# A transformer layer with routed experts on one core: both phases' ends reworked, PSUM banks dealt anew in phase 2

### What does this kernel compute?

```python
xn = layernorm(x)                                  # x: 8 x 1024 x 256
out = x + attention(xn, w_qkv, w_o) + ffn(xn, ...)

def attention(x, w_qkv, w_o):                      # 16 heads of 16
    q, k, v = split(x @ w_qkv)
    scores = where(causal, q k^T / sqrt(256), -1e30)
    return (softmax(scores) @ v) @ w_o

def ffn(x, rw1, rb1, rw2, rb2, ew1, eb1, ew2, eb2):   # 8 experts, 2 per token, 1024 rows each
    logits = relu(x @ rw1 + rb1) @ rw2 + rb2
    vals, ids = top_k(logits, 2);  probs = softmax(vals)
    pos = running count of the tokens of each expert     # kept if below 1024
    disp[ids, pos] = x
    h = relu(disp @ ew1 + eb1);  eo = h @ ew2 + eb2
    return sum over the 2 experts of eo[ids, pos] * probs
```

### What does the change do?

The tiles of SBUF are laid out in another order, and the barrier goes. S1 of unit 0 is spread over blocks 6 to 13, three pairs of tiles in each, in the banks of the transposes (`bT`); the first loads of phase 2 are issued within phase 1. The last block's `places` comes behind the first S2 and S1 of unit 0, and unit 0 gets its FFN parts from slot 35 on (`P` is its chunk's transposes). AV has one bank for both halves of the queries and S2 three; the transposes of the maxima (M0, M1) are uses of the FFN ring. A part is not started within two slots of the end of the part two before it. The first batch has no W parts, the last unit no S1. At the end, W2 and W3 are copied to a tile of exponentials, and the last four stores wait for the last scattered rows only.

```diff
-        USES = []
-        for g in range(NG):
-            USES += [(g, "H0", "A"), (g, "H1", "A"), (g, "H2", "A"), (g, "H3", "A")]
-            USES += [(g, k, "A") for k in WO_AT[g]]
-            USES += [(g, "S0", "D"), (g, "T", "D"), (g, "S1", "D")]
+        def parts_of(u):
+            b, g = u // NG, u % NG
+            wo = WO_AT[g] if b else []
+            nxt = ["T"] if u + 1 < U else []
+            top = ["M0"] if u + 1 < U else []
+            if u == 0:
+                return ["M1", "M0", "P", "H0", "H1", "H2", "H3", "S0", "T", "S1"]
+            return ["H0", "M1", "H1", "H2", "H3"] + wo + top + ["S0"] + nxt + ["S1"]
...
-        bS2 = banks[2:4]
-        bAV = banks[4:6]
+        bS2 = banks[2:5]
+        bAV = banks[5]
...
-        M_AT = {"M1": 1, "M0": 25}
+        FFN0 = 35
...
+                    if done == 0 and slot < NS * HG - 1:
+                        if k >= 2 and slot < ends[parts[k - 2]] + 2 or parts[k] == "M0" and slot < 18:
+                            late += room
+                            break
...
+        EARLY = list(range(6, 14))
+        def early_chunks(n, pair):
+            return [6 * EARLY.index(n) + 2 * pair + i for i in range(2)] if n in EARLY else []
...
+                if n == 3:
...
+                    for g in range(2):
+                        load_stack(ks[g], 1, TERMS_K, 0, g, qk_ready[g])
+                        load_stack(qs[g], 0, TERMS_Q, 0, g, qk_ready[g])
...
+                    load_w1(0)
+                    load_v(0, 0, 0)
...
                 if n:
                     positions(n - 1)
+                early(n, 0)
...
                     statistics(n + 2, n % 2, n // 2 + 2)
+                early(n, 1)
                 dve.wait_ge(l_ready, n + 1)
                 nc.vector.tensor_copy(ltp[:, :], bL[:, :]).then_inc(lt_done, 1)
+                early(n, 2)
...
-            dve.drain().then_inc(phase, 1)
...
-            for s in range(NS):
-                for j in range(HG):
-                    s1_chunk(0, s, j, 0)
...
-            pe.wait_ge(phase, 5)
...
-                bank = bS2[j % 2]
+                bank = bS2[(4 * s + j) % 3]
...
-                        s1_chunk(u + 1, s, j, g1)
+                    if u + 1 < U:
+                        s1_chunk(u + 1, s, j, g1, bS1)
+                    if u == 0 and slot == 0:
+                        places(NB - 1)
...
-                act.wait_ge(added, add_done(B, r - 2) if r >= 2 else add_done(B, -1))
+                    if r < 2 or u < U:
+                        n = [i for i, (v, kk) in enumerate(ADDS) if kk in (f"W{r}", f"W{(r + 2) % 4}") and i < ADD[(u, k)]]
+                        act.wait_ge(added, add_done(n[-1]) if n else add_done(-1))
...
-                add_wo(B - 1, r, add_done(B, r - 1))
+                    if u == U:
+                        add_wo(B - 1, r, add_done(ADD[(U - 1, "S1")]))
```

More of the change, by code:

```diff
@@ L294, in f_full @@
-        def f_full(b, g, k):
-            return b * FU + USE[(g, k)] + 1
+        def parts_of(u):
[6 more added lines that the diff above has]
+            return ["H0", "M1", "H1", "H2", "H3"] + wo + top + ["S0"] + nxt + ["S1"]
+        USES = [(u, k) for u in range(U) for k in parts_of(u)] + [(U, f"W{r}") for r in range(4)]
@@ new lines, in layer_kernel, with by_act, f_end, f_full @@
+        USE = {uk: n for n, uk in enumerate(USES)}
+        def by_act(k):
+            return k[0] in "HW"
+        def f_end(n):
+            u, k = USES[n]
+            if k[0] == "M":
+                return mp_ready, 1 + 2 * u + (1 if k == "M1" else 2) + 1
+            mine = by_act(k)
+            count = sum(by_act(kk) == mine and kk[0] != "M" for _, kk in USES[:n + 1])
+            return (f_act, count) if mine else (f_dve, count)
+        def f_full(u, k):
+            return sum(kk[0] != "M" for _, kk in USES[:USE[(u, k)] + 1])
@@ L297, in layer_kernel, with chunk_use @@
+        def chunk_use(u):
+            return USE[(u - 1, "T")] if u else USE[(0, "P")]
         ringF = banks[6:8]
         bS1 = banks[0:2]
-        bS2 = banks[2:4]
-        bAV = banks[4:6]
[L302 to L312, removed]
+        bS2 = banks[2:5]
@@ L315, in layer_kernel, with f_bank, add_done @@
+        bAV = banks[5]
+        def f_bank(u, k):
+            return ringF[USE[(u, k)] % 2]
+        ADDS = [uk for uk in USES if uk[1][0] in "SW"]
+        ADD = {uk: n for n, uk in enumerate(ADDS)}
+        def add_done(n):
+            return 16 + 16 * (n + 1)
         STEP2 = [(0, k) for k in range(4)] + [(1, k) for k in range(8)]
@@ L334, in layer_kernel, with plan @@
         ATT0, ATT1 = 20, 4
-        M_AT = {"M1": 1, "M0": 25}
-        def plan(g):
-            parts = [k for gg, k, _ in USES if gg == g and not (g == NG - 1 and k == "S1")]
+        FFN0 = 35
+        def plan(u):
+            g = u % NG
+            parts = parts_of(u)
             total = sum(WORK[k[0]] for k in parts)
@@ L346, in plan @@
                 n2, n1, av = widths(slot)
+                if u == U - 1:
+                    n1 = 0
                 own.append((n2 + n1 + 4 * av) / 256)
-                vec = 0.5 + 2.9 * n1 / 256 + (4.5 if ATT0 <= slot < ATT0 + 4 or (g and ATT1 <= slot < ATT1 + 4) else 0)
+                vec = 0.5 + 2.9 * n1 / 256 + (4.5 if ATT0 <= slot < ATT0 + 4 or (u and ATT1 <= slot < ATT1 + 4) else 0)
                 others.append(max(vec, 0.8 + 2.2 * n2 / 256))
+            first = FFN0 if u == 0 else 0
+            if u == 0:
+                total -= WORK["P"] + 2 * WORK["M"]
             level = 0.0
             while True:
-                fill = [max(0, round(max(o, level) - w)) for o, w in zip(others, own)]
+                fill = [max(0, round(max(o, level) - w)) if slot >= first else 0
+                        for slot, (o, w) in enumerate(zip(others, own))]
                 if sum(fill) >= total:
@@ L499, in _ @@
[L499 to L506, removed]
+            for n in range(NB):
+                loads(n // 2, n % 2)
+                stores(n // 2, n % 2)
+                if n == 3:
+                    for k in range(4):
+                        sp.wait_ge(q_stored[k], 16 + 16 * 2)
+                    sp.wait_ge(v_stored, 16 + 64 * 2)
+                    sp.wait_ge(k_ones, 1)
+                    for g in range(2):
+                        load_stack(ks[g], 1, TERMS_K, 0, g, qk_ready[g])
+                        load_stack(qs[g], 0, TERMS_Q, 0, g, qk_ready[g])
+                    sp.wait_ge(rw1_lo, 1)
+                    load_w1(0)
+                    load_v(0, 0, 0)
+                if n == NB - 2:
+                    store_max(0, 0, 0)
@@ L507, in _ @@
+            for k in range(4):
+                sp.wait_ge(q_stored[k], 16 + 16 * NB)
+            sp.wait_ge(v_stored, 16 + 16 * 4 * NB)
+            sp.wait_ge(s_outx, 16 * B)
             for i in range(2):
                 sp.wait_ge(x_ready[i], 16 * B)
[L509 to L522, removed]
@@ new lines, in _ @@
+                if g == 1 and b + 1 < B:
+                    sp.wait_ge(w2_split, 4 * (b + 1))
+                    load_w1(b + 1)
+                pack(u, 0)
+                if u + 1 < U:
+                    store_max(u + 1, 0, (u + 1) % NG)
+                if g == NG - 1 and b + 1 < B:
+                    sp.wait_ge(w1_split, 4 * (b + 2))
+                    load_w2(b + 1)
+            pack(U - 1, 1)
+            sp.wait_ge(added, add_done(len(ADDS) - 1))
+            for i in range(4):
+                sp.wait_ge(qk_ready[i], 192 * B)
@@ L577, in _ @@
+            for i in range(2):
+                sp.wait_ge(v_ready[i], 16 * U // 2)
+                sp.wait_ge(xd_ready[i], 16 * U // 2)
+            sp.wait_ge(w2_ld, 16 * B)
+            sp.wait_ge(m_rows[0], 16 * MROWS * (U + 1))
             for c in range(2):
@@ L701, in add_wo, with part @@
                 pool.dma_start(outf.rearrange("(b k t p) c -> b k p t c", k=4, t=2, p=P)[b, r, :, :, :],
[L702 to L705 removed]
+                               wo_rows(b, r), accum_op=ALU.add).then_inc(added, 16)
+            def part(u, k):
                 if k[0] == "H":
@@ new lines, in _ @@
+            for n in range(NB):
+                if n + 2 < NB:
+                    inverse_deviation(n + 2)
+                for k in range(4):
+                    third(n, k)
+                if n == NB - 1:
+                    for i in range(4):
+                        low_w(0, i, w1_hi, w1_split, w1h, w1l)
+                pool.wait_ge(slot_ready, n + 1)
+                settled()
+                for k in range(2):
+                    scatter(n, k)
+            pool.wait_ge(added, 16)
@@ new lines, in _ @@
+            pool.wait_ge(s_outx, 16 * B)
+            for u in range(U):
+                b, g = u // NG, u % NG
+                for slot in range(NS * HG):
+                    if slot % HG == HG - 1 and slot // HG in DIAG:
+                        mask(u, slot // HG)
+                    for k in after(u, slot, "W", 1):
+                        part(u, k)
```

(159 more changed lines are left out.)

536 lines of the change are left out of this document (175 added, 361 removed).

### Where does the old version spend its time?

The page is one execution under the profiler, slowest core; times in us unless marked ns, Lnnn a source line. Parts: engine busy times, 40 slices in busy tenths (PEclk is TensorE's granted clock), DMA queues, the critical chain, the costliest instruction groups (busy, mean ns, idle before and its releaser), DMA issues. The chain is left out here.

```text
span 1833.6 us, 36070 instructions
## 1 busy us (share of the span) xinstructions
PE 1751.1 (95%) x12166; PEld 1105.4 (60%) x12166; DVE 1388.1 (76%) x4133; ACT 1162.8 (63%) x2435; POOL 837.7 (46%) x834
## 2 busy tenths in 40 slices
PE   4999999996999999999999999999999999999995
PEld 3777777771565565556655665565556556655653
DVE  5676666658788788878887887888788878878883
ACT  3455554551777777766667777777666667777772
POOL 5455555554443543353444345443534444454333
PEclk9999999995999999999999999999999999999997
DMA  9565555475455635445444546354454446463653
GB/s 306 182 201 162 172 162 171 151 173 147 68 102 82 113 65 104 73 91 100 71 89 79 111 78 113 69 105 74 91 95 76 78 77 114 73 115 67 111 83 55
DMA packets 162632, 203.88 MB, mean 111 GB/s; under 512 B 27195, under 2 KB 136387, under 8 KB 162320
## 3 DMA queue, kind: packets, MB, share of 16 engines
q1 hardware_dynamic: 137136, 178.69, 43.3%
q0 software_dynamic: 25312, 22.90, 8.2%
HBM read 118.84 MB, written 94.96 MB: 117 GB/s over the span
## 5 line engine op out<-in xcount | busy, mean ns | idle before, releaser
L861 ACT ACTIVATE pt<-bank 128x512 f32<-128x512 f32 (+3 forms) x1536 | 746.8, 494 | 390.2 <-PE bank L1369 362.4
L1131 DVE CUSTOM_DVE_ANT_0 bank<-bank,causal 128x128 f32<-128x128 f32 (+3 forms) x1056 | 519.3, 498 | 203.2 <-PE bank L1358 181.8
L1358 PE MATMUL bank<-ks,qs 96*128 96x512 bf16 (+3 forms) x1584 | 528.9, 334 | 23.3 <-DVE mxB L1131 8.8
L1369 PE MATMUL bank<-qs,ks 98*128 98x512 bf16 (+3 forms) x1536 | 518.1, 337 | 12.8 <-ACT pt L861 10.3
L1134 DVE TENSOR_REDUCE mxB<-bank 128x1 f32<-128x512 f32 x528 | 354.7, 688 | 53.7 <-PE bank L1358 48.7
L1369 PEld LDWEIGHTS bank<-qs,ks 98*128 98x128 bf16 x1536 | 148.6, 97 | 310.8 <-ACT pt L861 221.5
L687 POOL TENSOR_SCALAR_AFFINE_SELECT pt<-pt 128x512 f32<-128x512 f32 x256 | 167.4, 654 | 352.6 <-ACT pt L861 351.4
L1390 PE MATMUL bank<-pt,vh 128*32 128x512 f32 (+3 forms) x3072 | 327.3, 498 | 0.0
L1358 PEld LDWEIGHTS bank<-ks,qs 96*128 96x128 bf16 x1584 | 156.7, 99 | 74.7 <-DVE mxB L1131 36.7
L710 POOL TENSOR_TENSOR hl<-hf,hh 128x512 fp32r<-128x512 f32 x128 | 162.9, 1278 | 35.0 <-ACT hh L902 34.8
L1254 PE MATMUL bank<-w2l,hh 128*128 128x256 f32 x512 | 173.4, 339 | 0.0
(11 more groups left out here) (158 smaller groups left out, 3243.0 us busy)
## 6 DMA issues: line engine op xcount, KB each, us to landing
ks<-qk_parts SPq DMA_DIRECT2D x204, 128.0 KB, 4.4
qs<-qk_parts SPq DMA_DIRECT2D x204, 128.0 KB, 7.1
qk_parts<-qst SPq DMA_DIRECT2D x64, 384.0 KB, 2.6
wstage<-in_L_ffn_ew_dram SPq DMA_DIRECT2D x18, 1024.0 KB, 6.3
vh<-v_ones SPq DMA_DIRECT2D x33, 512.0 KB, 3.6
v_ones<-vst SPq DMA_DIRECT2D x64, 256.0 KB
out_dram<-wob POOLq DMA_DIRECT2D x36, 256.0 KB, 4.5
xd<-disp SPq DMA_DIRECT2D x33, 272.0 KB, 8.7
```

The source lines that it names most:

```text
L861: nc.scalar.activation(pt[s % 2][:, j, 0:nq], bS2[j % 2][:, 0:nq], ACT.Exp, scale=RS).then_inc(exp_done, 1)
L1131: nc.vector.tensor_tensor_reduce(bank, bank, causal[:, 512 - nk:512], 1.0, LOWEST, ALU.add, ALU.max, accum_out=dst).then_inc(s1_max, 1)
L1358: o = mm(bank[:, 0:nk], qs[g][0:KR, qt // 4, j, P * (qt % 4):P * (qt % 4 + 1)], ks[g][0:KR, kc, j, 0:nk], start=True, stop=True)
L1369: o = mm(bank[:, 0:nq], ks[g][0:KR + MROWS, kt // 4, j, P * (kt % 4):P * (kt % 4 + 1)], qs[g][0:KR + MROWS, c, j, q0 - 512 * c:512], start ...
```

### How long did it take before?

| what | value |
|---|---|
| median of three runs | 1834.78 us |
| profiled execution, its own time / its span | 1835.39 us / 1833.6 us |
| mean granted TensorE clock | 0.979 |
| PE / PEld / DVE / ACT / POOL, busy share of the span | 95 / 60 / 76 / 63 / 46% |
| S1 maxima with mask, VectorE L1131 (1056) | 498 ns each |
| S1 maxima without mask, VectorE L1134 (528) | 688 ns each |
| exponentials, ScalarE L861 (1536) | 494 ns each |
| S1 matmuls L1358 (1584), S2 matmuls L1369 (1536) | 334 and 337 ns each |

### What happened to the run time?

About level: a run takes 0.36% more time than it did.

The kernel with the change takes 1841.05 us (median of seven runs, 1839.77 to 1844.03); the kernel before takes 1834.78 us. The ratio is 1.0036, with a 95% interval of 1.0025 to 1.0048: slower by 0.36%, where 1787 us were predicted. The profiled execution, the slowest of the seven, took 1844.03 us, with a span of 1842.3 us and a mean granted clock of 0.977.

What follows compares the result with a forecast made beforehand. TensorE was taken as the bound: a 45 us serial section between phases, near saturation after it. Seam and phase 1 -22, dummy passes -5, last unit -10, tail -8, S2 bank and maxima -3: sum -48, giving 1787 us (1768 to 1806).

Steps and rivals of the forecast that it cites:

- phase 1: Blocks 6 to 13 take in unit 0's S1; 48 reductions cost VectorE 27 us and fit, but its fixed order adds 12 us.
- the seam between the phases: Block 15 to unit 1: of 45 us of prologue and barrier, 8 us stay and 3 us are added; forecast -34 us.
- units 1 to 30 of phase 2: Unit 1 to unit 31: dummy output projections dropped (-5 us), third S2 bank against maxima in the FFN ring (-3); forecast -8.
- the third S2 bank and the maxima in this ring: Phase 2: the bank can return part of a small wait, maxima in the FFN ring may add some; -3 us.
- its unlikely case: Slower, chance 0.05: 24 early pairs each stall TensorE 2.5 us, the ring of maxima costs each unit 1 us; about 1845 us.
- the last block's choice of experts: At the seam, places(15) still waits for the last choice, so 8 us of the 45 stay.
- a unit 0 without FFN work in its first 35 of 48 slots: Start of phase 2: no FFN work in unit 0's first 35 slots costs 3 us more.
- The last unit without S1 and the unchained last stores: End: last unit an estimated 32 us instead of 42 (-10); tail without row wait and queued stores (-8).
- The dummy output projections of units 0 to 3: First batch of phase 2: its 48 dummy output-projection passes go; 47 matmuls took 4.92 us, so -5 us.
- the 7.7 us that TensorE's matmuls waited for exponentials: Phase 2: TensorE nearly saturated, waiting 7.7 us in 1,060 us; the third S2 bank can return part of it.

### Why was the prediction wrong?

The change makes the kernel slower (1841.05 us against 1834.78) because three waits, which come from the order in which an engine or a queue is given its work, take back more than its removed work brings. With these three orders turned and all else of the change kept, the kernel takes 1783.39 us, 51 us less than before. The step of the prediction that failed is that it sized each stage by the engines' busy time alone: it put 12 us on phase 1 (measured: 27.6), let 34 us come from the seam between the phases (13.9) and gave units 1 to 30 of phase 2 a gain of 8 us (they lost 10.9), with next to nothing for such waits. The largest of the three is the place of one transpose among the FFN's parts: with it moved alone the kernel takes 1811.14 us. The three, each measured alone:

1. **A clump of early loads, 20 us.** The prediction put 12 us on phase 1 for the early S1 tiles and looked at VectorE's and TensorE's time alone. It did not look at what the first loads of phase 2 do where the change issues them. Behind block 3 SyncE issued 24 loads of 128 KB, 1 MB of weights and 512 KB of V, and the x rows of block 6 behind them. The issuing alone took SyncE 13 us; the rows then landed after 18.8 us instead of 5.5. VectorE waited 23.7 us for them, and TensorE stood for 22.1 us. With the loads spread over blocks 2 to 7 the kernel takes 1821.18 us. With the x rows moved ahead of the clump it takes 1824.93 us: their place behind it was most of the cost, and the rest is the queue's backlog, which in that run held the next block's stores and x rows up by some 12 us. The Trainium skill, on its page DMA: Bandwidth & Descriptors, section Queues, rings and completion order, says that each DMA engine consumes the descriptors of a queue in order; the trace agrees, with the x rows issued at 143.8 us and landed at 162.6, behind the last stack load (157.4), the weights (159.9) and V (161.2). What the prediction did size, the early S1 tiles, took 5 us (blocks 6 to 13 take 196.4 us together instead of 191.3), not 12.

2. **The place of one transpose in a ring of two banks, 28 us.** The FFN parts of a unit take two PSUM banks in turn, and the change put M1, the transposes of a unit's late maxima, between H0 and H1, the first two parts of the hidden layer. The prediction summed the third S2 bank and the maxima in this ring to -3 us (measured: 14 us gained and 28 lost), and kept a cost of 1 us per unit for its unlikely case. That price was right: with M1 between H0 and H1, H1 falls on the bank of H0 and waits for ScalarE's copy. (The other half of that case, 24 early pairs that stall TensorE by 2.5 us each, did not come, and as written the case adds up to some 1865 us, not 1845.) With M1 ahead of H0 alone the kernel takes 1811.14 us, and units 1 to 30 save 0.94 us each. In the profile it is 22.6 us of TensorE's waits for that copy within 25 units, where the kernel before has none.

3. **The masks behind the scatters, 5 us.** The prediction counted 45 us between the phases, in which TensorE ran unit 0's S1 alone and stood at the barrier. It let 8 us of them stay, for the last block's choice of experts, and added 3 us for a unit 0 without FFN work in its first 35 of 48 slots: 34 us were to come from the seam. It brought 13.9. The barrier had hidden an order: GpSimd made the low parts of the weights (5 us) and eight scatters (10 us) before the first mask, so TensorE stood 9.6 us in its first AV step. With the masks ahead of the scatters the kernel took 1836.02 us: the first twelve slots of unit 0 took 13.2 us instead of 23.9, but some 6 us were lost again further on, most of it in a wait for the first expert's second weights. Two more parts of the seam's shortfall can be placed but not explained. The last 13 slots of unit 0 took 21.5 us where unit 12 takes 11.9, so crowding the FFN work there went with more than the 3 us allowed; neither earlier weights nor an earlier FFN start changed the time beyond its interval.
**What was right.** The last unit without S1 and the unchained last stores were forecast at -18 us and brought 15.9. The dummy output projections of units 0 to 3 were forecast at -5; units 1 to 3 took 121.7 us instead of 126.1 with M1 first and two S2 banks, where a later batch of four units took 168.1 us, about as before (168.4). One AV bank costs nothing that shows (1826.0 us with two, 1825.0 with one, otherwise equal).

**A term mis-sized the other way.** The third S2 bank was taken for a part of the 7.7 us that TensorE's matmuls waited for exponentials. It is worth 14 us (1825.03 us without it, 1811.14 with it), so the matmul row was the wrong one to bound it by. The weight loads of S2 waited 173.2 us for exponentials in the same stretch of the kernel before. The Trainium skill, on its page Perfetto Trace Analysis, section Identifying the Most-Contended Engine, warns that the matmuls' busy share is no good measure of how near TensorE is to its peak, and points to the busy share of the weight loads as one of two better ones; the runs agree, since without the bank the matmuls were busy for 98.8% of the stretch from 640 to 1700 us and the weight loads for 59%, and there were still 14 us to gain. The waits of the weight loads fell by as much, from 171.4 to 157.4 us; since most of them pass while matmuls run, that is agreement and not proof.

With the three orders turned, the parts of the forecast can be set beside the measured stretches: phase 1 +4.9 us (forecast +12), the seam -20.7 (-34), units 1 to 30 -14.6 (-8), the end -16.8 (-18); together -47 us in the profiled execution, and -51 by the medians, where -48 were forecast. So the sum was near for a kernel whose orders are right, but by luck, through errors that cancel; and the prediction failed in taking it for granted that they are.

### What carries over to other kernels?

When work moves to another stage, price the queues that it joins as well as the engines: list what stands behind it in each engine's program and each DMA queue, count the time that issuing it takes, and ask who waits for that. In a ring of two banks, count which tile falls on which bank after every insertion: one tile put between two neighbours makes the second wait for the first. Removing a barrier pays only as far as the first items behind it are not queued behind the last items ahead of it.

### What did the runs show of the hardware that was not expected?

- 24 loads of 128 KB, 1 MB of weights and 512 KB of V, issued by SyncE within 13 us, held up a 512 KB load behind them by 13 us more (18.8 us to landing instead of 5.5), and phase 1 by some 20. SyncE issued the 24 one per 0.5 us, but they landed one per 1.0 us: the first 3.6 us after its issue, the last 15.1.
- Behind such a backlog the issuing itself grew slow: in the run with the x rows ahead of the clump, four stores took SyncE 15.9 us to issue, against 2.7 us a block before.
- An S2 bank more, where TensorE counts as 99% busy, gave 14 us.
- A wait of at most 1.1 us per unit, 22.6 us in 25 units by the waits view, was worth 23 us there when it went, and 28 us over 30 units.
- With all three orders turned and the second weights early, TensorE counted as busy for 19.4 of 20 us while the granted clock was 0.50 to 0.53.
